# Four moves in a fused attention and expert layer: warm-up products, router transposes, second sends, weight loads

## The diff under test

Four parts. TensorE makes 25 products on a zeroed tile before anything else, into a bank that no one reads. The transposes of the router (turn_rows) stand behind the output products of their head instead of ahead of its attention products. The second sends go one head later: the first of them from head 14 to 15, the second from head 15 to head 0 of the next sequence, with the address writes and the wait for all four moved along. SyncE issues the load of the next weight piece ahead of the stores of the last one.

```diff
--- before.py
+++ after.py
@@ -62,6 +62,8 @@
 
 RAW = 1
 
+WARM = 25
+
 RW = D + 1
 DCONST = E * E + 16 + 2 * NM + E
 
@@ -234,6 +236,7 @@
         p_xe = cut(6, P)
 
 
+        warm = sem("warm")
         x_in = sem("x_in")
         x1_in = sem("x1_in")
         x_rest_in = sem("x_rest_in")
@@ -557,9 +560,9 @@
             clear(*parts_left.pop(0))
             piece_in(NATT)
             for k in range(NK):
-                keep(k)
                 if k + 1 < NK:
                     piece_in(NATT + k + 1)
+                keep(k)
                 if 1 <= k % 5 <= 3 and parts_left:
                     clear(*parts_left.pop(0))
             assert not parts_left
@@ -767,12 +770,9 @@
                     if h == 11 and b is not LAST:
                         pe.wait_ge(rope_mul, j0 + 15)
                         transpose_xn(b + 1)
-                    if b is not FIRST and h + soon in (4, 5):
+                    if b is not FIRST and h + soon == 5:
                         pe.wait_ge(max_done[1], j0 + h + 3)
-                        if h + soon == 4:
-                            turn_rows(b, soon)
-                        if h + soon == 5:
-                            gate_scores(b, soon)
+                        gate_scores(b, soon)
                     pe.wait_ge(pt_lo, j0 + h + 1)
                     if h % GH == 0:
                         pe.wait_ge(v_lo, b * 4 + h // GH + 1)
@@ -788,6 +788,9 @@
                         if b is FIRST and h % 2 == 1:
                             wait_pieces(pe, pieces_for("output", h - 1))
                         output((h - 1) % N)
+                    if b is not FIRST and h + soon == 4:
+                        pe.wait_ge(max_done[1], j0 + h + 3)
+                        turn_rows(b, soon)
 
             def closing():
 
@@ -974,6 +977,9 @@
                 return nc.values_load(at, engines=(mybir.EngineType.PE,), min_val=0,
                                       max_val=E - 1, skip_runtime_bounds_check_because="an expert of the list")
 
+            pe.wait_ge(warm, 1)
+            for _ in range(WARM):
+                pe.matmul(bank[7][:, 0:S], pts[0][:, 0, :], pts[0][:, :, :], start=True, stop=True)
             pe.wait_ge(ident_in, 16)
             pe.wait_ge(first_xn, 1)
             for c in range(DC):
@@ -1412,6 +1418,7 @@
                 nc.vector.scalar_tensor_tensor(resid[:, t, :], back[t][:, D:], wtop[:, 1, t:t + 1], resid[:, t, :],
                                                ALU.mult, ALU.add).then_inc(fin_last, 1)
 
+            nc.vector.memset(pts[0][:, :, :].bitcast(F32), 0.0).then_inc(warm, 1)
             nc.vector.memset(mhalf[:, :], -0.5)
             dve.wait_ge(x_in, 16)
             norm_stats(0)
@@ -1801,20 +1808,18 @@
                             weigh(b)
                         if h + soon == 12:
                             address(b, b - 1)
-                        if h == 14:
+                        if h == 15:
                             second_place(b)
-                        if h == 15:
-                            next_own(b)
                     if (b is not LAST or h + 3 < N) and j0 + h + 3 >= WHOLE:
                         pool.wait_ge(qkt_hi, j0 + h + 4 - WHOLE)
                         low((h + 3) % N)
                     if h == 6 and b is not LAST:
                         rsqrt(mv_done, vare_done, rstd_done, b + 2, ST)
                     if b is not FIRST:
-                        if h == 1:
-
+                        if h == 0 and b > 1:
+                            send(xn2[:, 1, :], 1, 1)
+                        if h == 2:
                             wait(pool, scattered, 64 * (b - 1))
-                        if h == 2:
                             rsqrt(mv2_done, vare2_done, rstd2_done, b, ST)
                         if h + soon == 5:
                             store_turned(b, b - 1)
@@ -1837,11 +1842,10 @@
                             pool.wait_ge(xt_stored, 16 * b)
                         if b is not LAST and h == 13:
                             send(xn2[:, 1, :], 0, 1)
-                        if h == 14:
+                        if h == 15:
                             pool.wait_ge(own_done, 3 * b - 1)
                             send(xn2[:, 0, :], 1, 0)
-                        if h == 15:
-                            send(xn2[:, 1, :], 1, 1)
+                            next_own(b)
                             pool.wait_ge(xt_stored, 16 * b)
 
                     for n in split_now(b, h - 1):
```

## What the kernel has to compute

```python
x = x + attn(layernorm(x), wq, wk, wv, wo)         # 16 heads of 128, rotary q and k, causal softmax
x = x + moe(layernorm(x), gate_w, w1, w3, w2, sw1, sw3, sw2)
# moe: softmax over 8 experts, the 2 best of them, weights normalised to 1;
# per expert silu(x @ w1) * (x @ w3) @ w2 with 176 inner features;
# plus a shared expert of 352 inner features: silu(x @ sw1) * (x @ sw3) @ sw2
```

## The kernel as it stood

| what | value |
|---|---|
| time, median of 3 runs (lowest, highest) | 731.71 us (731.58, 732.68) |
| the profiled execution's own time | 731.76 us |
| its span | 729.7 us |
| busy: TensorE products / weight loads | 714.3 us (98%) / 687.1 us (94%) |
| busy: VectorE / ScalarE / GpSimd | 616.6 (85%) / 527.1 (72%) / 507.0 us (69%) |
| chain that ended last, by engine | PE 87%, DVE 5%, POOL 4%, issue 1%, DMA 1%, ACT 1% |
| product bank<-xnt_hi,w_hi of 128x256, x512 | mean 284 ns |
| TensorE waits: for xn at the start / for xnt_lo (L1129) / for pt_lo | 6.2 us, 1 time / 0.9 us, 1 time / 0.7 us, 2 times |
| granted TensorE clock, mean | 1.000 |

### Its profile

One profiled execution on the slowest core, in us unless ns is written; L12 is line 12 of the kernel. 1 busy time (PEld: TensorE's weight loads), 2 busy tenths in 40 slices (PEclk: granted clock), 3 DMA queues, 4 the chain that ended last, 5 costly groups with the idle time before them and its releaser, 6 DMA issues.

```text
span 729.7 us, 16434 instructions
## 1 busy us (share of the span) xinstructions
PE 714.3 (98%) x5465; PEld 687.1 (94%) x5465; DVE 616.6 (85%) x1773; ACT 527.1 (72%) x1664; POOL 507.0 (69%) x531
## 2 busy tenths in 40 slices
PE   5999999999999999999999999999999999999997
PEld 5999999999999999999999989999999989999997
DVE  6888899989998989898989887989898966776557
ACT  5787777777777777677777776777777765666564
POOL 4997467787778777877787777777866623544545
PEclk9999999999999999999999999999999999999999
DMA  6664214221422143213312331121454374344382
GB/s 204 172 185 153 81 31 140 108 93 29 140 106 90 41 140 118 77 56 132 131 61 63 127 116 37 45 97 38 147 193 157 143 257 130 118 120 133 103 300 99
DMA packets 51212, 85.91 MB, mean 118 GB/s; under 512 B 8633, under 2 KB 43417, under 8 KB 49529
## 3 DMA queue, kind: packets, MB, share of 16 engines
q1 hardware_dynamic: 47080, 73.44, 30.4%
q0 software_dynamic: 4048, 11.42, 4.4%
HBM read 60.12 MB, written 44.59 MB: 143 GB/s over the span
## 4 chain that ended last, share of the span: by engine, by line
PE 87%; DVE 5%; POOL 4%; issue 1%; DMA 1%; ACT 1%; SPq 0%; POOLq 0%; DVEq 0%
PE bank L659 65%; PE bank L709 5%; PE bank L699 4%; PE bank L718 3%; DVE work L1098 2%; POOL work L486 2%; PE bank L951 1%; PE bank L932 1%; PE bank L846 1%; DVE work L1091 1%; POOL qkt_lo L1781 1%; PE bank L701 1%; PE bank L907 1%; PE bank L963 1%; PE bank L967 1%
## 5 line engine op out<-in xcount | busy, mean ns | idle before, releaser
L486 POOL TENSOR_TENSOR work<-work 128x512 f32<-128x512 f32 x127 | 165.0, 1299 | 51.8 <-DVE work L1098 48.7
L1781 POOL TENSOR_TENSOR qkt_lo<-work,qkt_hi 128x512 fp32r<-128x512 f32 x112 | 145.0, 1294 | 73.1 <-ACT qkt_hi L1539 73.1
L1098 DVE TENSOR_TENSOR work<-bank,sinn 64x512 f32<-64x512 f32 x256 | 176.2, 688 | 3.4
L659 PE MATMUL bank<-xnt_hi,w_lo 128*128 128x256 f32 x512 | 149.0, 291 | 1.9 <-DVE xnt_lo L1423 1.0
L659 PE MATMUL bank<-xnt_lo,w_hi 128*128 128x256 f32 x512 | 145.6, 284 | 0.0
L659 PE MATMUL bank<-xnt_hi,w_hi 128*128 128x256 f32 x512 | 145.5, 284 | 0.0
L1539 ACT CAST qkt_hi<-work 128x512 fp32r<-128x512 f32 x112 | 69.6, 621 | 84.8 <-POOL work L486 84.5
L1546 ACT ACTIVATE work<-work,bias 128x128 f32<-128x128 f32 (+1 forms) x256 | 112.7, 441 | 0.5 <-DVE bias L1107 0.5
L1091 DVE TENSOR_TENSOR work<-bank,cosn 128x512 f32<-128x512 f32 x128 | 88.0, 687 | 20.7 <-PE bank L659 20.0
L659 PEld LDWEIGHTS bank<-xnt_hi,w_lo 128*128 128x128 f32 x512 | 98.5, 192 | 2.9 <-DVE xnt_lo L1423 1.4
L659 PEld LDWEIGHTS bank<-xnt_hi,w_hi 128*128 128x128 f32 x512 | 98.9, 193 | 0.4
(11 more groups left out here) (202 smaller groups left out, 2126.4 us busy)
## 6 DMA issues: line engine op xcount, KB each, us to landing
rows_by_expert<-in_zero_t SPq DMA_DIRECT2D x17, 1028.0 KB
weights_split<-stage SPq DMA_DIRECT2D x40, 176.0 KB, 1.9
w_lo<-weights_split SPq DMA_DIRECT2D x4, 1408.0 KB, 9.8
w_lo<-results_by_token SPq DMA_DIRECT2D x16, 256.0 KB, 5.4
w_lo<-rows_by_expert SPq DMA_DIRECT2D x24, 128.5 KB, 2.1
w_hi<-weights_split SPq DMA_DIRECT2D x2, 1536.0 KB, 6.8
stage<-in_L_ffn_w SPq DMA_DIRECT2D x32, 88.0 KB, 2.1
weights_split<-stage SPq DMA_DIRECT2D x20, 128.0 KB, 2.0
```

The source lines that it names most:

```text
L486: eng.tensor_tensor(roped[:, a], rope_cos[:, a], rope_sin[:, a], ALU.add).then_inc(rope_add, 1)
L659: mm = pe.matmul(out, lhs[a], rhs[b], start=start and n == 0, stop=stop and n == 2, skip_group_check=more)
L1098: op = nc.vector.tensor_tensor(rope_sin[lo:lo + 64, a], p_qk[a][hi:hi + 64, :, :], sn, ALU.mult)
L1781: nc.gpsimd.tensor_tensor(qkt[a][1][:, :, :], roped[:, a], qkt[a][0][:, :, :], ALU.subtract).then_inc(qkt_lo, 1)
```

## A guess before measuring

TensorE, busy 98% of the span, was taken to bound the kernel, so only its waits could be won: 0.5 + 1.9 + 0.5 + 0.4 = 3.3 us, from 731.7 to 728.4 us, range 726.9 to 730.9 us.

## On the chip

The edit hardly moved the run time (-0.47%).

| | before | changed |
|---|---|---|
| time, median of 6 executions (lowest, highest) | 732.36 us (731.58, 732.68) | 728.39 us (727.80, 730.06) |
| ratio, 95% interval | | 0.9953 (0.9939 to 0.9966) |
| the profiled execution's own time / its span | 731.76 / 729.7 us | 729.91 / 727.9 us |
| first router products begin at | 117.26 us | 117.94 us |
| from there to those of sequence 6 (five gaps) | 362.45 us | 360.49 us |

Between the medians the change made the kernel 4.0 us faster; the ratio of the table stands for 3.4 us, with 2.5 to 4.5 us as its interval. The three stretches in the middle of the table are the measure for all that follows: they are read from the starts of the router products (gate_scores) on the timeline of one profiled execution each. The warm-up products act in the first, the load order and the later sends mainly in the second, and the moved transposes in the third.

A forecast was written before the change was run, and what follows sets the result against it.

The forecast's parts named there:

- Sequence 6: Attention sequence 6, 2.2 us too long: ending ScalarE's 1.97 us and GpSimd's 1.67 us waits should win 1.9 us.
- 0.5 us of like losses in other sequences: Attention sequences other than 6: similar waits there were counted on to give another 0.5 us.
- with one send in each head the later place costs nothing: GpSimd's second sends: one head later the first send has landed, and each head has one send; no cost was counted.
- The start: First projection: warm-up products raise the clock and end VectorE's 0.56 us wait; TensorE's 2 us shrink to about 0.5 us.
- VectorE's wait bounds the gain: Kernel start: only VectorE's 0.56 us wait goes; later work runs through GpSimd's rotary sums, splits and transfers, leaving about 0.5 us.
- the way to the other side: Before first scores: 2 us idle drops the clock; with ScalarE's new waits, 4 us lost against 3 won, 732.7 us; slower 0.06.
- Router transposes: Last sequence: they waited 0.54 us; placed behind the output products, about 0.4 us of it is hidden.
- The feared wait of ScalarE for the later transposes: ScalarE before its copy: expected within slack; in the slower case 0.3 us in each of seven sequences.

## Afterwards

### Why the prediction was right, and where its steps were not

The forecast was 728.4 us, 3.3 us less than 731.7 us, with losses of 2.2 us in one attention sequence as its largest term; measured were 728.39 us against 732.36 us, 4.0 us less. That the time was met to 0.01 us is luck: the start of the sum was 0.65 us too low, and the gain 0.7 us too small. **The main cause is the two waits in the attention sequences that the load order and the later sends took away together**: in a kernel with just these two parts the time fell by 2.6 us (732.16 to 729.55), and the distance over five sequences from 362.45 to 360.45 us. The load order is the stronger of the two: alone it took 2.2 us, the later sends alone 0.4 us, with an interval that reaches to no difference.

**Sequence 6: right, in mechanism and size.** The forecast took 1.9 of the 2.2 us by which this sequence was longer than the one before it. The gap between its router products fell from 74.12 to 72.15 us, by 1.97. ScalarE's 1.97 us wait for a weight piece and GpSimd's 1.67 us wait for its own stores are both gone from the trace. With only the load moved, the gap fell by 1.16 us, and GpSimd's wait, still 1.89 us, held the rest. From head to head TensorE's period shows the two apart: behind ScalarE's wait one head took 5.45 us instead of 4.33 us, behind GpSimd's wait three heads took 0.8 us too long in all. Moving the load alone mended the first place, moving the sends alone the second, both together both.

**0.5 us of like losses in other sequences: wrong, nothing came in sum.** The four gaps of the other sequences sum to 288.33 us before and 288.34 us after. The losses were there and went: one gap had three heads that took 0.56 us too long in all, and it shrank from 72.49 to 72.06 us; another had 0.14 us in one head. But in each of these sequences another head grew by 0.23 us, from 4.53 to 4.76 us, which took it all back; the gap that had no loss grew from 71.82 to 72.08. The step that failed is that with one send in each head the later place costs nothing. The send now stands at head 0 of the next sequence, and the chain of waits of the changed kernel, which ran along TensorE there before, goes through it:

```profile
168.63 0.99 POOL rows_by_expert L1917
169.62 0.03 issue
169.65 1.32 POOL work L489
170.96 0.02 issue
170.99 0.62 ACT qkt_hi L1546
...
178.95 1.48 DVE xn L1261 x2
180.43 0.34 DVE pt_lo L1125
180.77 0.04 issue
180.81 0.62 PE bank L662 x3
```

Before, no send stood there, and the rotary sum began 1.2 us earlier, right behind the split ahead of it (GpSimd's timeline):

```profile
168.46 1.29 POOL L486 TENSOR_TENSOR work<-work 128x512 f32<-128x512 f32 x1
```

The store's 0.99 us on GpSimd delays the rotary sum of that head, with it ScalarE and VectorE, and three heads later, where VectorE also normalises the rows (1.48 us), TensorE waits for the low part of the probabilities. With the sends moved alone these waits came 8 times (1.8 us), with the load moved alone twice (0.7 us), as before the change; so the moved sends make them. The Trainium skill, page "GPSIMD Engine Reference", section "When to use GPSIMD", says that a DMA issued through this engine has its descriptors made by the engine's own cores; the 0.99 us row on GpSimd, with its next sum starting 0.03 us after, agrees.

**The start: the mechanism right, the size wrong in both directions.** Forecast were 0.5 us, limited to VectorE's 0.56 us wait for the first projection. Where the clock stays high the start comes 0.9 to 1.0 us earlier: 1.0 with the warm-up products alone, 0.9 with all parts and 13 more products in TensorE's idle time before the first scores. The step that failed is that VectorE's wait bounds the gain. In the execution with the warm-up products alone, VectorE's first rotary product began at 10.37 us and not at 11.37: besides the wait, the low part of a weight piece that stands ahead of it came earlier as well (9.76 us instead of 10.12). In the profiled execution of the change the start instead lost 0.7 us. The prediction had named this as the way to the other side: TensorE idle for 1.89 us before the first scores, the clock at 0.52 behind it. Between the two kinds of execution lie 1.6 us (117.94 and 116.36), and 729.91 less 1.6 is 728.3, near the median of the six. That the other execution near 730 us had the same fall fits, but it has no trace. With the idle time filled none of five executions came over 729.1 us, and the profiled one kept its clock; that the filling is the reason rests on this one trace. The Trainium skill, page "TensorE: Matmul & The Clock Gate", section "Part 1: The HAM clock gate", says that the array falls to half its clock when it has been idle. The trace agrees, with 0.52 behind the 1.89 us; in the execution of another kernel that was idle for 1.42 us there, the clock stayed at 1.00.

**Router transposes: right.** Forecast were 0.4 us in the last sequence; the gap into it fell by 0.54 us (68.28 to 67.74), and with the transposes left in place it stays at 68.31 with a wait of 0.76 us before them. The feared wait of ScalarE for the later transposes did not come: its trace has 0.4 us in one place, as before.

**Why the sum came out closer than its terms.** By the profiles, an execution that keeps its clock wins 0.9 at the start, 2.0 over the five gaps and 0.5 into the last sequence, 3.4 us. The median moved by 4.0 us, since the profiled execution of before was itself 0.6 us under its median. That the missing 0.5 us of the other sequences and the 0.4 to 0.5 us too little at the start cancel is luck. The parts do not add up one by one: the warm-up products alone took 2.5 us and the load order alone 2.2 us, yet with the rest in place the warm-up products bring 0.8 us between the medians, and by the ratios nothing that is clear of noise. Part of what they win alone lay in the gap of sequence 6, which they do not touch by program and which the load order empties anyway; that this shift is a matter of when transfers meet the engines is argued, not shown.

### What to carry to other kernels

Where one engine is busy 98% of the time, compare the period of the repeated stage from round to round: the one round that is 2 us longer than its neighbours leads to waits that no total shows. Then compare the parts of that round: a part of 5.45 us among parts of 4.33 us says which wait it was. In a queue that issues both the loads that someone waits for and the stores that no one waits for, the loads go first. When a chore of an engine off the main path is moved, look at what stands behind it in its new place: a send of 1 us on GpSimd turned up three heads later as a wait of TensorE. And warm-up products pay only as far as the clock stays in the idle time behind them.

### What the hardware showed that was not expected

Behind an idle stretch of 1.89 us the granted clock fell to 0.52 until 18 us in one execution, though TensorE had been busy for most of the 11 us ahead of it; after 1.42 us, in another kernel's execution, it did not fall. The clock column can miss slow products: in the kernel before it reads 1.00 from 8 to 12 us, where the products take 0.41 us, as they do at 0.52 in the changed kernel. Two programs differed in a stretch where their instructions are the same: the distance between the router products of sequences 5 and 6 was 74.12 us in the kernel before and 72.92 us with nothing but warm-up products added 400 us earlier, in one execution of each.
